# A graph layer and an expert layer in one kernel: the last two strips' notes placed by products on chip, matrices fetched in longer pieces, b1 spread to all partitions by TensorE

### Which function is being tuned?

```python
# x: 4096 x 256, adj: 4096 x 4096; E = 8 experts, K = 2
A = adj + eye(4096)
d_inv_sqrt = rsqrt(sum(A, axis=1))
A_hat = A * d_inv_sqrt[:, None] * d_inv_sqrt[None, :]
x = x + elu((A_hat @ layernorm(x)) @ w)                 # graph layer
y = layernorm(x)                                        # the rows that the experts read
logits = y @ gate_w + gate_b
topk_vals, topk_idx = top_k(logits, 2)
weights = one_hot(topk_idx) . softmax(topk_vals)
h = relu(y @ w1[e] + b1[e])                             # 256 -> 512, per expert
x = x + sum_e weights[:, e] * (h @ w2[e] + b2[e])       # 512 -> 256
```

### What was edited?

The notes of strips 3 and 2 (`routes[-2]`, `routes[-1]`) are no longer sent. Their places are worked out on VectorE, turned into one-hots of lane and slot (`own_places`), and added to the table of slots by 16 fp32 products (`place_own`). The table of the other notes is fetched once those have landed. Five low parts of matrices go to GpSimd (`BY_POOL`), and `tables` stands behind the low parts of matrices 12 to 15. Matrices are fetched as `(p k) f` (4 KB in a piece for each partition) in place of `(k p) f` (2 KB and 1 KB), and for that the normalised rows and `h` are written with their columns in another order. `b1` is loaded into 32 partitions behind the fetch of matrix 8, and 8 fp32 products of 512 columns, copied out by ScalarE, spread it to 128; on TensorE they stand ahead of the transposes of the last two units.

```diff
@@ -65,9 +65,16 @@
 
 LEAVES = (42, 45, 48, 50, 53, 56, 60)
 ROUTES = [(7, 6), (5, 4), (1,), (0,), (3,), (2,)]
-BY_POOL = ()
-AFTER = ((3, 4, 5), (6, 7), (8, 9, 10, 11, 12, 13, 14, 15))
+BY_POOL = (7, 8, 9, 10, 11)
+AFTER = ((3, 4, 5, 6), (12, 13, 14, 15))
 STAGES = 6
+
+BIASES = 8
+FROM = 32
+
+SLOT_HOTS = 7
+
+WHOLE = float(2 ** 23)
 
 NOTES = 3
 
...
@@ -413,6 +425,17 @@
     paged = room[:, 0:P * NOTE * PAGES // P].rearrange("p (c r) -> p c r", c=PAGES // P)
     owner = room[:, P * NOTE * PAGES // P:P * NOTE * PAGES // P + PAGES // P * SLOTS].rearrange("p (c q) -> p c q", q=SLOTS)
     room = room[:, P * NOTE * PAGES // P + PAGES // P * SLOTS:]
+    hots_at = E * NT + 4 * E
+
+    def lane_hot(n):
+        if n < 8:
+            return eb[:, n // 2, n % 2 * P:(n % 2 + 1) * P]
+        return xh[:, n // 4 % 2, 2 + n // 2 % 2, n % 2 * P:(n % 2 + 1) * P]
+
+    def slot_hot(n):
+        at = hots_at + n % SLOT_HOTS * 2 * SLOTS
+        return room[:, at:at + 2 * SLOTS].rearrange("p (d q) -> p d q", d=2)
+
 
     ps_prod = ps("ps_prod", [P, 2, SUB, C])
     ps_x = ps("ps_x", [P, 2, BW])
...
@@ -420,6 +443,7 @@
     halves = [ps_prod[:, 0], ps_prod[:, 1], ps_x.rearrange("p h (a c) -> p (h a) c", c=C)]
     xt_parts = [ps_x.rearrange("p h i -> p (h i)"), ps_prod[:, 1].rearrange(flat)]
     y_parts = [ps_y.rearrange("p h i -> p (h i)"), ps_prod[:, 0].rearrange(flat)]
+    spread_at = [ps_prod[:, k // 2, k % 2 * 2:k % 2 * 2 + 2, :].rearrange(flat) for k in range(4)]
     ps_gate = ps_y[:, 0, 0:NT * E].rearrange("p (t e) -> p t e", e=E)
     ps_deg = ps_y[:, 1, 0:NT]
     ps_rank = ps_y[:, 1, NT:NT + NT * E].rearrange("p (t e) -> p t e", e=E)
...
@@ -534,7 +563,7 @@
 
     def fetch(eng, n):
         src = matrix(n)[0]
-        eng.dma_start(staged(n).rearrange("p (k f) -> p k f", f=src.shape[1]), src.rearrange("(k p) f -> p k f", p=P)
+        eng.dma_start(staged(n).rearrange("p (k f) -> p k f", f=src.shape[1]), src.rearrange("(p k) f -> p k f", p=P)
                       ).then_inc(weights_loaded[n], 16)
 
     def rows_gone(eng, n):
...
@@ -629,11 +658,13 @@
             elif STAGED[n - len(BETWEEN)] % 2 == 0:
                 free(plan.holders[kept + STAGED[n - len(BETWEEN)] // 2])
             fetch(sp, n)
-        for k in range(kept):
-            free(plan.holders[k])
-        sp.dma_start(b1a[:, :, :], b1.rearrange("e f -> (e f)").partition_broadcast(P)).then_inc(b_loaded, 16)
-        sp.dma_start(b2a[:, :, :], b2.rearrange("e f -> (e f)").partition_broadcast(P)).then_inc(b_loaded, 16)
-        sp.wait_ge(b_loaded, 32)
+            if n == BIASES:
+                for k in range(kept):
+                    free(plan.holders[k])
+                sp.dma_start(b1a[0:FROM, :, :], b1.rearrange("e f -> (e f)").partition_broadcast(FROM)
+                             ).then_inc(b1_loaded, 16)
+                sp.dma_start(b2a[:, :, :], b2.rearrange("e f -> (e f)").partition_broadcast(P)).then_inc(b_loaded, 16)
+        sp.wait_ge(b_loaded, 16)
         for q in range(2):
             sp.wait_ge(rows_stored[q], 16 * len(units[:-2][q::2]))
             sp.wait_ge(x2_stored[q], 16 * len(units[:-2][q::2]))
...
@@ -705,11 +736,14 @@
                 row_roots(b)
             if kind == "note":
                 send_notes(*b)
-        for route in routes[-2:]:
-            send_notes(route, 0)
+        for n in BY_POOL[:3]:
+            low_part(n)
         for q in range(NOTES):
-            pool.wait_ge(notes_sent[q], 16 * 2 * sum(v.count for v in routes[q::NOTES]))
+            pool.wait_ge(notes_sent[q], 16 * 2 * sum(v.count for v in routes[:-2][q::NOTES]))
+        pool.wait_ge(x2_ready, len(units))
         pool.dma_start(paged[:, :, :], pages).then_inc(notes_loaded, 16)
+        for n in BY_POOL[3:]:
+            low_part(n)
 
     @block.scalar
     def _(act):
...
@@ -777,7 +811,8 @@
             half, skip = (unit.u % 2, 0) if unit not in units[-2:] else (1, unit.tile - units[-2].tile)
             for k in range(unit.count):
                 at = slice(skip + k, skip + k + 1)
-                last = act.activation(xh[:, unit.u % 2, k, :], acc[:, unit.tile + k, :], ACT.Identity,
+                last = act.activation(xh[:, unit.u % 2, k, :].rearrange("p (c f) -> p f c", c=KC),
+                                      acc[:, unit.tile + k, :].rearrange("p (f c) -> p f c", c=KC), ACT.Identity,
                                       bias=shift[:, half, at], scale=rstd[:, half, at])
             last.then_inc(xh_ready, 1)
 
...
@@ -832,11 +868,17 @@
                 weigh(b)
             if kind == "high":
                 high_part(b)
-        def store(unit):
+        def store_x2(unit):
+            act.wait_ge(x2_ready, unit.u + 1)
+            act.dma_start(of_unit(sums, unit), acc[:, unit.tile:unit.tile + unit.count, :]
+                          ).then_inc(last_stored[1], 16)
+
+        def store_rows(unit):
             act.wait_ge(xh_ready, unit.u + 1)
             act.dma_start(of_unit(rows, unit), xh[:, unit.u % 2, 0:unit.count, :]).then_inc(last_stored[0], 16)
-            act.dma_start(of_unit(sums, unit), acc[:, unit.tile:unit.tile + unit.count, :]
-                          ).then_inc(last_stored[1], 16)
+        def keep_bias(e):
+            act.wait_ge(b1_spread, e + 1)
+            act.activation(b1a[:, e, :], spread_at[e % 4], ACT.Copy).then_inc(b1_kept, 1)
 
         left, right = units[-2:]
         late = iter(range(len(BETWEEN), len(MATRICES)))
...
@@ -845,18 +887,25 @@
         turned_rows(units[-3])
         exps(right)
         relus(right)
+        high_part(next(late))
+        store_x2(left)
+        high_part(next(late))
+        keep_bias(0)
+        store_x2(right)
+        for e in range(1, 4):
+            keep_bias(e)
+        normalise_rows(left)
+        normalise_rows(right)
+        weigh(routes[-2])
+        turned_rows(left)
+        turned_rows(right)
+        store_rows(left)
+        store_rows(right)
         for n in range(4):
             high_part(next(late))
-        weigh(routes[-2])
-        normalise_rows(left)
-        normalise_rows(right)
-        turned_rows(left)
-        turned_rows(right)
-        store(left)
-        store(right)
-        for n in range(3):
-            high_part(next(late))
         weigh(routes[-1])
+        for e in range(4, E):
+            keep_bias(e)
         for n in late:
             high_part(n)
 
...
@@ -1053,10 +1103,22 @@
             dve.tensor_tensor(note[:, out, 1, 0:n, 1], note[:, out, 0, 0:n, 1], col[:, 1, 0:n], ALU.mult
                               ).then_inc(note_ready, 1)
 
+        def rank(unit):
+
+            here, tiles = slice(unit.at, unit.at + unit.count), slice(unit.tile, unit.tile + unit.count)
+            dve.wait_ge(rank_made, unit.u + 1)
+            step(dve.tensor_tensor(lg[:, here, :], ps_rank[:, tiles, :],
+                                   region[:, 0:1, :].broadcast_to([P, unit.count, E]), ALU.add))
+            last = dve.tensor_tensor(region[:, 0, :], region[:, 0, :], ps_new, ALU.add)
+            if unit is routes[-2]:
+                last = last.then_inc(place_ready, 1)
+                dve.wait_ge(place_ready, unit.u + 1)
+            else:
+                step(last)
+
         def slots():
 
             full = room[:, 0:E * NT].rearrange("p (e t) -> p e t", t=NT)
-            pick = room[:, E * NT:E * NT + 4 * E].rearrange("p (c k e) -> p c k e", c=2, k=2)
             steps = consts[:, at_const["step"]].unsqueeze(1).broadcast_to([P, E, NT])
             dve.wait_ge(x2_ready, len(units))
             step(dve.tensor_tensor(ex[:, 3, :], region[:, 0, :], region[:, 1, :], ALU.subtract))
...
@@ -1064,6 +1126,39 @@
             step(dve.tensor_reduce(ex[:, 2, :], full, AX.X, ALU.add))
             step(dve.tensor_tensor_scan(ex[:, 1, :], ones_b[:, 0:E], ex[:, 2, :], 0.0, ALU.mult, ALU.add))
             step(dve.tensor_tensor(ex[:, 0, :], ex[:, 1, :], ex[:, 2, :], ALU.subtract))
+            step(dve.scalar_tensor_tensor(ex[:, 3, :], ex[:, 0, :], float(P), region[:, 1, :], ALU.mult, ALU.subtract))
+            step(dve.tensor_tensor(lg[:, :, :], lg[:, :, :], ex[:, 3:4, :].broadcast_to([P, TOGETHER, E]), ALU.add))
+            step(dve.tensor_tensor(cand[:, :, :, :], hot[:, :, :, :],
+                                   lg[:, :, :].unsqueeze(1).broadcast_to([P, 2, TOGETHER, E]), ALU.mult))
+            step(dve.tensor_reduce(spot[:, 0, :, :], cand[:, :, :, :], AX.X, ALU.add))
+            step(dve.tensor_scalar(spot[:, 1, :, :], spot[:, 0, :, :], 1.0 / P, 0.5 / P - 0.5, ALU.mult, ALU.add))
+            step(dve.tensor_scalar(spot[:, 1, :, :], spot[:, 1, :, :], WHOLE, -WHOLE, ALU.add, ALU.add))
+            step(dve.scalar_tensor_tensor(spot[:, 0, :, :], spot[:, 1, :, :], -float(P), spot[:, 0, :, :], ALU.mult, ALU.add))
+            dve.wait_ge(exp_ready, len(routes))
+            step(dve.tensor_scalar(col[:, 2, :], col[:, 1, :], 1.0, None, ALU.add))
```

(114 more changed lines are left out.)

### What does the profiler show before the change?

One profiled execution on the slowest core, in us unless ns is written; L12 is line 12 of the kernel. 1 busy time (PEld: TensorE's weight loads), 2 busy tenths in 40 slices (PEclk: granted clock), 3 DMA queues, 4 the chain that ended last, 5 costly groups with the idle time before them and its releaser, 6 DMA issues. The chain is left out here.

```text
span 825.8 us, 16204 instructions
## 1 busy us (share of the span) xinstructions
PE 718.9 (87%) x5436; PEld 682.2 (83%) x5437; DVE 515.1 (62%) x1045; ACT 391.3 (47%) x549; POOL 317.8 (38%) x418
## 2 busy tenths in 40 slices
PE   4879789999999999999999940189999999999980
PEld 4869789999999999999999940178888888888870
DVE  3666766687785856777765777045656656656650
ACT  3767664646455555675556363023333333433430
POOL 3000000000000001223487878247777777777740
PEclk9899999999999999999999955589999999999995
DMA  9986888776667677566899679324444444444436
GB/s 334 403 359 260 331 327 315 291 264 241 262 221 274 229 278 296 180 231 243 290 148 210 124 200 245 94 58 71 71 72 69 76 69 71 76 65 75 76 43 212
DMA packets 55991, 160.12 MB, mean 194 GB/s; under 512 B 7360, under 2 KB 37184, under 8 KB 43328
## 3 DMA queue, kind: packets, MB, share of 16 engines
q1 hardware_dynamic: 38896, 136.89, 48.9%
q0 software_dynamic: 15904, 19.35, 14.6%
q10 hardware_dynamic: 1136, 3.15, 1.2%
HBM read 141.20 MB, written 22.35 MB: 198 GB/s over the span
## 5 line engine op out<-in xcount | busy, mean ns | idle before, releaser
L1187 PE MATMUL ps_prod<-w1r,w2r 128*128 128x256 f32 x1664 | 309.1, 286 | 10.4 <-DVE w2r L917 6.6
L1187 PEld LDWEIGHTS ps_prod<-w1r,w2r 128*128 128x128 f32 x1664 | 264.4, 194 | 11.1 <-DVE w2r L917 7.1
L1187 PE MATMUL ps_prod<-w1l,w2r 128*128 128x256 f32 x832 | 237.1, 285 | 0.0
L917 DVE TENSOR_TENSOR w2r<-raw,w2r 128x2048 fp32r<-128x2048 f32 x55 | 126.0, 2292 | 79.4 <-ACT w2r L740 79.1
L740 ACT ACTIVATE w2r<-raw 128x2048 fp32r<-128x2048 f32 x55 | 105.2, 1912 | 123.8 <-PE ps_prod L1187 101.0
L1187 PEld LDWEIGHTS ps_prod<-w1l,w2r 128*128 128x128 f32 x832 | 161.4, 194 | 0.0
L1431 POOL DMA_INDIRECT sums<-yo,dst x71 | 112.8, 1588 | 45.2 <-ACT yo L1460 41.2
L696 POOL MEMSET eb<- 128x256 f32 x1 | 0.3, 317 | 298.2 <-DVE w1l L942 298.2
L1455 ACT ACTIVATE hr<-ps_ht 128x512 fp32r<-128x512 f32 x71 | 42.7, 602 | 117.4 <-PE ps_ht L1547 117.4
L672 POOL DMA_INDIRECT notes<-note,place x64 | 82.5, 1288 | 24.1 <-issue 18.9
L1539 PE MATMUL ps_o<-w2r,hr 128*128 x284 | 85.6, 302 | 3.6 <-issue 2.0
(11 more groups left out here) (183 smaller groups left out, 1310.6 us busy)
## 6 DMA issues: line engine op xcount, KB each, us to landing
raw<-adj_in SPq DMA_DIRECT2D x55, 1024.0 KB, 6.7
raw<-adj_rows_in SPq DMA_DIRECT2D x18, 1024.0 KB, 8.0
spare_l<-adj_rows_in SPq DMA_DIRECT2D x9, 1024.0 KB, 7.7
spare_r<-adj_rows_in SPq DMA_DIRECT2D x8, 1024.0 KB, 7.7
spare_r<-adj_in SPq DMA_DIRECT2D x5, 1024.0 KB, 6.6
ring_end<-w_in SPq DMA_DIRECT2D x9, 512.0 KB, 8.4
acc<-x_in SPq DMA_DIRECT2D x8, 512.0 KB, 12.3
spare_l<-adj_in SPq DMA_DIRECT2D x4, 1024.0 KB, 7.0
```

Source lines behind the costliest of these rows:

```text
L917: dve.tensor_tensor(al[:, b.n % 2, :, :], ring(b.slot), ar[:, b.n % 2, :, :].bitcast(F32), ALU.subtract).then_inc(a_low, 1)
L1187: last = pe.matmul(halves[b.group.half][:, i, :], lhs, rhs, start=(b.first and sub == 0 and i % 2 == 0 and q == 0), stop=(b.closes and sub ...
```

### What were the times without the change?

| what | number |
|---|---|
| median of 3 runs | 828.51 us (828.03 to 833.76) |
| the profiled execution: its time, its span | 827.79 us, 825.8 us |
| PE, DVE, ACT, POOL busy, share of the span | 87%, 62%, 47%, 38% |
| stretch 486 to 500 us: PE, DVE, ACT, POOL busy | 6.20, 10.71, 7.47, 11.26 us |
| stretch 500 to 515 us: PE, DVE, ACT, POOL busy | 0.00, 11.00, 5.28, 12.26 us |
| stretch 515 to 534 us: PE, DVE, ACT, POOL busy | 2.99, 2.22, 0.00, 3.45 us |
| granted clock in 470 to 486, 486 to 500, 500 to 515, 515 to 534, 534 to 560, 560 to 825 us | 0.78, 0.50, 0.50, 0.50, 0.81, 0.97 |
| DMA share in 470 to 486, 486 to 500, 500 to 515, 515 to 534 us | 0.90, 0.81, 0.89, 0.43 |
| `b1a<-b_in`, 2048 KB: issued at, time to landing | 505.93 us, 15.2 us |
| `b2a<-b_in`, 1024 KB: issued at, time to landing | 506.41 us, 18.5 us |

### What did the forecast say?

The last strips' own chain, behind the spread of b1, was taken to set the end: transposes at 495 us plus 34 less 1 put the first gather at about 528.5, 5.5 us earlier, giving 822.5 us, between 814 and 831.

### Did it help?

Change in run time: +2.9%.

The changed kernel took 851.26 us (median of 6, 850.02 to 855.21), the kernel before 828.27 us beside it (median of 6, 826.12 to 833.76). The ratio is 1.0287 with a 95% interval of 1.026 to 1.0314, so the change made the kernel slower by 23 us. The profiled execution has a span of 853.1 us; at 855.21 us it is the longest of the six, so some 4 us of what it shows over the kernel before are its own.

A forecast was written before the change was run, and what follows sets the result against it.

The forecast's parts named there:

- The wait for GpSimd's last notes goes: Before the table of notes is read back: the 7.42 us wait for GpSimd goes, as the 16 last notes are taken out.
- The spread's start: On TensorE ahead of the last transposes: b1, queued behind six matrices, put at 484 to 486 us.
- The spread's length: Eight products of 512 columns on TensorE: 14 us at 1.76 us each, or 7 us if the clock rises; transposes at 495.
- From the transposes to the first gather: Chain of the last strips: 15.2 us old work, 12.2 added, 4.6 low parts, 2 tables and gather; 34 less perhaps 1.
- The last product: Start of the stretch that ends at the first gather; the forecast gave no shift for it.
- The expert layer: After the first gather: 90% busy on TensorE and paced by GpSimd, it should stay as it is.
- The way to the other side: b1 lands at 488, spread ends at 502, GpSimd's subtractions delay last fetches: 837 us; slower by over 1% given 0.12.

### Why was the prediction wrong?

The main cause of the loss is the place of the spread of b1: its products stand on TensorE ahead of the transposes of the last two units, and four of its copies on ScalarE ahead of the rows that these transposes read. Each engine keeps to its order, so everything that follows from those transposes (logits, ranks, places, tables, the first gather) waited until b1 had come in and eight fp32 products were done. From the last addition of a product to the transposes it took 34.8 us in place of 12.1 us. With the spread taken out the kernel took 1.0012 times the time of the kernel before; with the same products moved behind the last ranks on TensorE, and their copies behind the last gate weights on ScalarE, 1.0021; in its place, 1.0287.

Point by point:

- **The wait for GpSimd's last notes goes: right.** It was 7.42 us. With the spread and the long pieces taken out, so that the placing on chip is left with GpSimd's subtractions, the kernel is 0.79% faster than the one before (ratio 0.9921), and the first gather comes 5.1 us earlier. That this is near the 5.5 us forecast for the whole change is luck: the forecast had the transposes 7 us later than before and 33.5 us from there to the gather, and this kernel has them 1.5 us earlier and takes 42.4 us.
- **The spread's start, put at 484 to 486 us: this is the step that failed.** b1 landed at 504.2 us, 19 us after the middle of that. It stands behind six matrices of 512 KB, and the estimate was read from the fourth of them, for which a wait ended at 484.85 us in the kernel before. The sixth landed there at 490.5 us, so that trace already put b1 beyond 490 us: 5.5 us of the 19. The 1.5 MB less to broadcast could not bring it forward, as the old broadcasts were issued at 505.93 us, when the six had long landed; nor did the longer pieces (median 9.2 us to landing against 8.4 us, with nothing else changed). The changed kernel began to issue the six at 476.66 us in place of 470.11: another 6.5 us. The last 7 us are slower landing: the sixth took 20.7 us in place of 16.9, and b1, issued at 481.69 us, took 22.5 us and landed 2.9 us after it. What slowed them is open; b1 and 1 MB for b2 are now in the same queue, and with the short pieces b1 took 21.7 us, nearly as long.
- **The spread's length, 7 to 14 us, taken as about 10: mis-sized.** It was 14.0 us. The price of 1.76 us a product at clock 0.50 was right; the hope that the clock would rise was not. The transposes, forecast for 495 us, came at 518.15, by 19 us for the start and 4 us for the length.
- **From the transposes to the first gather, 33.5 us: mis-sized, 41.3 us measured.** The sum left out that GpSimd's new subtractions would stop VectorE. Four of VectorE's steps were 9.6 us too long. With the subtractions taken off GpSimd the stretch took 31.7 us in one execution, so the sum of VectorE's work itself was 2 us too high. With the 19 and 4 us above, these 8 us make up the 31 us by which the first gather came later than forecast (559.49 against 528.5).
- **The last product, taken to stay in place: open.** It came 7.5 us later in the profile of the changed kernel, and 2 to 9 us later in all five profiles in which the placing stands together with the spread or the long pieces, but not with the placing alone (0.4 us) or the long pieces alone (-1.1 us). By the ratios to the kernel before, the long pieces cost 0.25% alone and 0.9% beside the placing without the spread (0.9921 against 1.0012). In the changed kernel ScalarE waited 7.4 us for an adjacency block there. In the four variants of it that keep the spread or the long pieces such waits came to 3.6 us (with short pieces) and 8.7 to 13.8 us (with long ones); in the kernel before, with the placing alone and with the long pieces alone there was none. One profile for each kernel does not tell a cause from how transfers happen to meet.
- **The expert layer, taken to stay as it is: nearly.** It took 1 to 4 us more in the five kernels with long pieces (292.9 to 296.0 us, against 291.4 to 292.5 in the three without). VectorE's step into `h`, whose output is strided in them, takes 1.09 us in place of 0.69. That this step is the cause is likely, not shown; the long pieces alone cost 0.25%.
- **The way to the other side was named and was the right one**, b1 late and the clock at 0.50, but with b1 at 488 us and 837 us for the kernel. GpSimd's subtractions were named in it too, for holding back fetches; what they cost came through VectorE's steps. It was given a chance of 0.12, and the range ended at 831 us.

### What carries over to other kernels?

Work that fills an idle engine is free only behind everything on that engine that others wait for: ask of each new operation what it waits for itself, and what stands behind it in the engine's order, on every engine that takes a part in it. The landing of a transfer is found from what stands in its queue at its own issue, not from its size: start from the landing of the last transfer in front of it (here 490.5 us in the kernel before, where 485 was taken). And element work of low priority that is given to GpSimd is paid for by VectorE where it falls on VectorE's chain of small steps (here 9.6 us).

### What did the runs show of the hardware?

The granted clock did not rise during the spread. The windows view of the changed kernel for the 14 us of the products (stretch, length, busy us of PE, PEld, DVE, ACT and POOL, clock, DMA share, GB/s):
```profile
504.00:518.00 14.00, 13.80 (x16) 5.08 (x16) 0.00 (x0) 4.88 (x9) 0.00 (x0) 0.50 0.30 120
```
TensorE was busy for 13.80 of 14.00 us with products of 32 rows and 512 columns in fp32, after some 18 us of idling, and stayed at 0.50, 1.2 GHz. With the same products moved behind the last ranks it had idled only 1.15 us just ahead of them; they took 14.02 us and the clock was 0.50 again. In the expert layer of the kernel before, on 128 rows, the mean clock was 0.81 from 534 to 560 us and 0.97 after it. What of this keeps the clock down was not tried.

Matrices in pieces of 4 KB landed no sooner than in pieces of 2 KB and 1 KB: in the kernel before with nothing but the long pieces changed, the median over the nine transfers into `ring_end` was 9.2 us, against 8.4 us, in one profile of each. And an output with a stride of 128 elements made VectorE's step on 512 elements go from 691 to 1096 ns (1091 with nothing but the long pieces changed), and ScalarE's step into the normalised rows, whose output has the same stride, from 590 to 822 ns.
